# One predicated copy of 512 instead of two of 256 in the sort of a graph network

### What does this kernel compute?

```python
xW = jnp.einsum('ni,rio->rno', x, W)
msgs = xW[etype, src]
seg = etype * N + dst
agg = jax.ops.segment_sum(msgs, seg, num_segments=R * N)
cnt = jax.ops.segment_sum(jnp.ones_like(seg, dtype=x.dtype), seg, num_segments=R * N)
agg = agg / jnp.maximum(cnt, 1.0)[:, None]
agg = agg.reshape(R, N, -1).sum(axis=0)
return agg + x @ root + bias
...
edge_index = jnp.stack([src, dst])
h = jnp.maximum(_layernorm(x, axis=-1), 0.0)
x = x + _L0_gnn_ref(h, L0_gnn_weights, L0_gnn_roots, L0_gnn_biases, edge_index, edge_type_8)
h = jnp.maximum(_layernorm(x, axis=-1), 0.0)
x = x + _L1_gnn_ref(h, edge_index, L1_gnn_weight, L1_gnn_att, L1_gnn_bias)
```

### What was edited?

`other` is a copy of all values with the two halves of each pair exchanged, made by ScalarE with a reversed step. One predicated copy of 512 elements puts it over the values where the mask is set; the mask has one element for each pair, and is read for both halves through a step of zero. The maxima of the keys are now always written ahead of the copy of the values, and the semaphore between the two copies is gone.

```diff
-        kept = st.enter_context(nc.sbuf_tensor("n_kept", [P, FREE // 2], f32))
+        other = st.enter_context(nc.sbuf_tensor("n_other", [P, FREE], f32))
...
+        def in_pairs(t, k):
+            return t.rearrange("p (b h k) -> p b h k", h=2, k=k)
...
                 v.tensor_tensor(swap, ka, kb, ALU.is_gt).then_inc(compared, 1)
                 v.tensor_tensor(low, ka, kb, ALU.min)
-                keys_first = turned or turn or flip is not None
-                if keys_first:
-                    high_keys = v.tensor_tensor(high, ka, kb, ALU.max)
-                    if turn and flip is None:
-                        high_keys.then_inc(asked, 1)
-                    else:
-                        new_keys(high_keys)
-                dve.wait_ge(compared, n + 1)
-                dve.wait_ge(kept_ready, n + 1)
-                v.copy_predicated(va, swap, vb).then_inc(moved, 1)
-                if not keys_first:
-                    new_keys(v.tensor_tensor(high, ka, kb, ALU.max))
+                high_keys = v.tensor_tensor(high, ka, kb, ALU.max)
+                if turn and flip is None:
+                    high_keys.then_inc(asked, 1)
+                else:
+                    new_keys(high_keys)
                 if flip is not None:
...
-                dve.wait_ge(moved, n + 1)
-                v.copy_predicated(vb, swap, kept[:, :].rearrange("p (b k) -> p b k", k=k)).then_inc(settled, 1)
+                dve.wait_ge(compared, n + 1)
+                dve.wait_ge(other_ready, n + 1)
+                swaps = m[:, n % 2, :].rearrange("p (b h k) -> p b h k", h=1, k=k).to_broadcast([P, FREE // (2 * k), 2, k])
+                v.copy_predicated(in_pairs(V[:, :], k), swaps, in_pairs(other[:, :], k)).then_inc(settled, 1)
...
                 of = bank_v if turned else V
-                copied = nc.scalar.activation(kept[:, :].rearrange("p (b k) -> p b k", k=k), halves(of[:, :], k)[0], ACT.Copy)
+                copied = nc.scalar.activation(in_pairs(other[:, :], k), in_pairs(of[:, :], k)[:, :, ::-1, :], ACT.Copy)
                 if turned:
                     copied = nc.scalar.activation(V[:, :], bank_v[:, :], ACT.Copy)
-                copied.then_inc(kept_ready, 1)
+                copied.then_inc(other_ready, 1)
```

More of the change, by code:

```diff
@@ L533, in dst_sort @@
         m = st.enter_context(nc.sbuf_tensor("n_m", [P, 2, FREE // 2], i32))
-        kept = st.enter_context(nc.sbuf_tensor("n_kept", [P, FREE // 2], f32))
-        keyed, compared, moved, settled, kept_ready = sem("n_keyed"), sem("n_compared"), sem("n_moved"), sem("n_settled"), sem("n_kept_ready")
+        other = st.enter_context(nc.sbuf_tensor("n_other", [P, FREE], f32))
+        keyed, compared, settled, other_ready = sem("n_keyed"), sem("n_compared"), sem("n_settled"), sem("n_other_ready")
         asked, keys_turned, values_turned = sem("n_asked"), sem("n_keys_turned"), sem("n_values_turned")
+        def in_pairs(t, k):
+            return t.rearrange("p (b h k) -> p b h k", h=2, k=k)
         def halves(t, k):
-            pairs = t.rearrange("p (b h k) -> p b h k", h=2, k=k)
+            pairs = in_pairs(t, k)
             return pairs[:, :, 0, :], pairs[:, :, 1, :]
@@ L562, in vector @@
                 low, high = halves(K[1 - cur][:, :], k)
-                va, vb = halves(V[:, :], k)
                 swap = m[:, n % 2, :].rearrange("p (b k) -> p b k", k=k)
```

### What does the profiler show before the change?

One profiled execution on the slowest core, in us unless ns is written; L12 is line 12 of the kernel. 1 busy time (PEld: TensorE's weight loads), 2 busy tenths in 40 slices (PEclk: granted clock), 3 DMA queues, 4 the chain that ended last, 5 costly groups with the idle time before them and its releaser, 6 DMA issues. The chain is left out here.

```text
span 4707.2 us, 66271 instructions
## 1 busy us (share of the span) xinstructions
PE 3072.6 (65%) x15675; PEld 2455.6 (52%) x15675; DVE 2673.8 (57%) x8981; ACT 1606.3 (34%) x3704; POOL 3160.6 (67%) x2785
## 2 busy tenths in 40 slices
PE   0136666666565399999666655447777777548786
PEld 0125666444343266666444433346666666447775
DVE  9987776544444278883433333234444444588886
ACT  2247887433333222222211112134555555300000
POOL 0037676777777777664777777867777777327776
PEclk9998988888888788988888888755555555569998
DMA  1027998444444399998334444323333333224443
GB/s 37 0 91 240 304 313 296 45 43 65 64 68 66 34 313 318 348 355 319 51 34 53 63 64 67 40 78 106 103 104 106 106 104 103 67 84 155 153 152 111
DMA packets 345408, 614.88 MB, mean 131 GB/s; under 512 B 63039, under 2 KB 168118, under 8 KB 344886
## 3 DMA queue, kind: packets, MB, share of 16 engines
q0 software_dynamic: 177856, 181.84, 22.1%
q1 hardware_dynamic: 135030, 345.64, 21.3%
q10 hardware_dynamic: 32256, 84.42, 5.3%
HBM read 344.53 MB, written 267.12 MB: 130 GB/s over the span
## 5 line engine op out<-in xcount | busy, mean ns | idle before, releaser
L1351 PE MATMUL ps<-e_Sw,e_hid 128*128 128x512 f32 (+3 forms) x1600 | 650.5, 564 | 545.5 <-ACT e_hid L1318 272.7
L1402 POOL DMA_INDIRECT s_xin<-out,s_gidx x784 | 745.4, 951 | 247.9 <-issue 227.6
L1351 PEld LDWEIGHTS ps<-e_Sw,e_hid 128*128 128x128 f32 x1600 | 369.1, 242 | 830.0 <-ACT e_hid L1318 296.8
L1256 POOL DMA_INDIRECT out<-e_msg,put_i x398 | 629.4, 1581 | 173.7 <-issue 163.2
L1256 POOL DMA_INDIRECT y_scratch<-e_msg,put_i x398 | 618.3, 1554 | 177.7 <-issue 149.8
L1292 DVE TENSOR_SCALAR e_Sw<-ps,key_a,w_a 128x512 f32<-128x512 f32 (+3 forms) x800 | 433.4, 605 | 484.9 <-PE ps L1343 484.4
L1609 POOL DMA_INDIRECT out<-g_msg,g_pidx x392 | 384.4, 981 | 250.5 <-DVE g_msg L1649 134.0
L1331 ACT ACTIVATE e_msg<-ps 128x512 f32<-128x512 f32 x200 | 119.3, 597 | 1055.1 <-DMA out<-e_msg,put_i 609.7
L1434 DVE TENSOR_TENSOR s_hid<-s_xin,bias_bc 128x1024 f32<-128x1024 f32 x98 | 120.8, 1233 | 505.9 <-DMA s_xin<-out,s_gidx 505.9
L1478 PE MATMUL ps<-ident,s_hid 128*128 128x128 f32 x784 | 192.8, 428 | 273.3 <-ACT s_hid L915 273.3
L1486 PE MATMUL ps<-wg,s_hidT 128*128 128x128 f32 x784 | 305.4, 493 | 67.3 <-ACT s_hidT L1459 67.3
(11 more groups left out here) (298 smaller groups left out, 6756.2 us busy)
## 6 DMA issues: line engine op xcount, KB each, us to landing
d_xin<-in_x SPq DMA_DIRECT2D x98, 512.0 KB, 5.9
y_scratch<-d_yo SPq DMA_DIRECT2D x98, 512.0 KB, 4.4
d_xin<-y_scratch SPq DMA_DIRECT2D x98, 512.0 KB, 8.2
d_rin<-in_x SPq DMA_DIRECT2D x98, 512.0 KB, 6.3
out<-d_yo ACTq DMA_DIRECT2D x98, 512.0 KB, 7.7
spool_scratch<-d_grow SPq DMA_DIRECT2D x126, 256.0 KB, 6.5
e_back<-spool_scratch ACTq DMA_DIRECT2D x126, 256.0 KB, 2.7
o_scratch<-s_xin SPq DMA_DIRECT2D x98, 256.0 KB, 2.0
```

Of the source, the lines that this page charges most:

```text
L1256: nc.gpsimd.indirect_dma_start(target, bass.IndirectOffsetOnAxis(ap=put_i[:, t:t + 1], axis=0), msg[b % RING][:, t % U, :], None, compute_ ...
L1351: mm = nc.tensor.matmul(ps[2 + s % 2][:, u * P:GRP], hid[s % 2][:, u, :], Sw[s % 2][:, u, u * P:GRP], start=u == 0, stop=u == U - 1)
L1402: nc.gpsimd.indirect_dma_start(xin[s][:, side * U + u, :], None, rows, bass.IndirectOffsetOnAxis(ap=gidx[s][:, side, u:u + 1], axis=0)).th ...
```

### How long did it take before?

| what | value |
|---|---|
| time, median of 3 runs | 4738.21 us (4706.74 to 4743.35) |
| time of the profiled run | 4709.03 us |
| its span | 4707.2 us |
| granted TensorE clock, mean | 0.786 of full |
| VectorE busy, 16 to 100 us | 83.72 of 84 us |
| VectorE busy, 100 to 180 us | 75.60 of 80 us |
| VectorE busy, 180 to 296 us | 110.47 of 116 us |
| ScalarE busy, 16 to 296 us | 63.8 us |
| TensorE busy, 16 to 296 us | 31.6 us |

### Faster or slower?

New time over old: 0.9938, so faster.

| | before | after |
|---|---|---|
| time, median | 4727.72 us (20 runs, 4706.27 to 4745.39) | 4697.45 us (20 runs, 4677.37 to 4715.3) |
| time of the profiled run | 4709.03 us | 4693.09 us |
| its span | 4707.2 us | 4691.3 us |
| first copy of the sorted keys starts | 293.5 us | 268.3 us |
| first load of the dense phase starts | 297.3 us | 271.4 us |

The ratio of after to before is 0.9938, with a 95% interval of 0.9924 to 0.9951: 29 us less (23 to 36 us). The first load behind the sort starts 25.9 us earlier, and the copying out of its keys 25.2 us; the rest lies in how the waits for the last transposes fall between the two.

A forecast was written before the change was run, and what follows sets the result against it. The prediction took VectorE to bound the destination sort; minus 6, minus 20, plus 3 and minus about 2 us sum to minus 25 us, giving 4713 us, range 4685 to 4742.

The forecast's parts named there:

- Where it acts: Destination sort, 136 compare-and-exchange stages: VectorE is busy nearly throughout, so its savings come off the end one for one.
- One copy of 512 for two of 256 in the other 92 stages: Sort stages with k not 1 or 2: one wide copy holds VectorE 0.60 us, replacing 0.67; minus 6 us.
- The 44 stages with k of 1 and 2: Sort: contiguous wide copy takes 0.60 us instead of 1.00 and somewhat slower neighbours; about 0.45 us each, minus 20 us.
- How the copy walks: Sort, k of 1 or 2: strided values make a predicated copy hold VectorE 0.50 instead of 0.33 us; comparison stays 0.42.
- ScalarE's longer copy fits the stage: Each sort stage: ScalarE's copy grows from 423 to about 630 ns; the chain of 1.40 us fits under 1.60.
- The turns: 14 sort stages after a turn: ScalarE wait grows 0.2 us each, plus 3; lost wait between copies gives back about 2.
- The rival: Sort: mask read twice through zero step slows every wide copy; plus 48 us, ending at 4786; slower by over 1%: 0.04.

### Why was the prediction right, and where its parts were off?

The main cause of the measured 29 us (0.9938 of before) is the order in which the predicated copy writes. In 44 of the 136 stages the distance k is 1 or 2. There each of the two old copies wrote one or two elements and skipped as many, and took 0.72 us instead of about 0.43. The new copy writes 512 elements in a row and holds VectorE for 0.61 us at every k. With one wide copy left but its old strides put back, it held VectorE for 1.08 us at k of 1 and 2, and the sort ended 19.5 us later (first load behind it at 290.9 instead of 271.4 us). With the number of copies put back to two and no gaps, the sort ended only 7.8 us later, at 279.2 us. The two parts, 19.5 and 7.8, come to 27.3 where the whole is 25.9. The difference of 1.4 us holds what the two parts share and what the other edits did: the maxima written ahead, the dropped semaphore and ScalarE's longer copy. No run takes these apart.

A stage lasts from the start of its comparison to the start of the next one. Summed over the sort, from the first comparison to the copying out of the keys, in us:

| stages | how many | before | after | less | expected less |
|---|---|---|---|---|---|
| k of 4 or more, not behind a turn | 80 | 134.8 | 129.3 | 5.5 | 5.4 |
| k of 4 or more, behind a turn | 12 | 27.1 | 23.3 | 3.8 | 0.8, less what the turns cost |
| k of 2 | 21 | 43.9 | 34.2 | 9.7 | 9.5 |
| k of 1, with a flip of signs | 15 | 46.6 | 40.8 | 5.8 | 6.8 |
| k of 1, ahead of a turn, no flip | 8 | 24.0 | 23.4 | 0.6 | 3.6 |
| all | 136 | 276.4 | 251.1 | 25.3 | 25 |

The rows behind it, before and then after: a stage with k of 1 and a flip, from comparison to comparison; the transposes of the keys at the end of a stage with k of 1, and the copying back of the keys; and the last stage with k of 2, from comparison to comparison.

```profile
56.26 0.46 DVE L567 TENSOR_TENSOR n_m<-K_a 128x256 int32<-128x256 f32 x1
...
58.58 0.45 DVE L567 TENSOR_TENSOR n_m<-K_a 128x256 int32<-128x256 f32 x1
...
105.53 1.11 PE L407 MATMUL ps<-ident,K_a 128*128 128x128 f32 x4 [1.06 <-DVE K_a L571]
...
106.78 0.72 DVE L560 COPY K_a<-ps 128x512 f32<-128x512 f32 x1
...
289.13 0.42 DVE L567 TENSOR_TENSOR n_m<-K_a 128x256 int32<-128x256 f32 x1
...
291.20 0.46 DVE L567 TENSOR_TENSOR n_m<-K_a 128x256 int32<-128x256 f32 x1
```

```profile
51.16 0.41 DVE L569 TENSOR_TENSOR n_m<-K_a 128x256 int32<-128x256 f32 x1
...
53.10 0.41 DVE L569 TENSOR_TENSOR n_m<-K_a 128x256 int32<-128x256 f32 x1
...
96.07 1.11 PE L407 MATMUL ps<-ident,K_a 128*128 128x128 f32 x4 [1.06 <-DVE K_a L571]
...
97.22 0.69 DVE L563 COPY K_a<-ps 128x512 f32<-128x512 f32 x1 [0.26 <-PE ps L407]
...
264.39 0.41 DVE L569 TENSOR_TENSOR n_m<-K_a 128x256 int32<-128x256 f32 x1
...
266.01 0.40 DVE L569 TENSOR_TENSOR n_m<-K_a 128x256 int32<-128x256 f32 x1
```

- **Where it acts.** The prediction said that VectorE bounds the sort and that time saved there comes off the end one for one. The first load behind the sort started 25.9 us earlier. With useless VectorE work put behind the sort, which moved that load back by 24.7 us, the ratio rose from 0.9938 to 0.9989, about 24 us, give or take 12. This fits. VectorE does not bound all of the sort, though: at the turns TensorE does, as told below.
- **One copy of 512 for two of 256 in the other 92 stages: minus 6 us.** It expected the copy to hold the engine for 0.60 us; it was 0.61. A plain stage went from 1.68 to 1.61 us, and the 80 such stages gave 5.5 us. The Trainium skill, "VectorE: DVE Perf Modes", section on the TRN2 errata, has 58 cycles plus, without a performance mode, one for each element at 0.96 GHz. An estimate from that is 327 and 594 ns for 256 and 512 elements. The trace agrees within 3%, with 0.335 and 0.61 us, if this is taken from start to start; the durations of one instruction are longer, 0.42 and 0.72 us.
- **The 44 stages with k of 1 and 2: 0.45 us each, minus 20 us.** They gave 16.1 us, and this is the term that was too large. Stages with k of 2 went from 2.07 to 1.61 us, as expected. The 15 with k of 1 and a flip of signs gave 0.36 to 0.41 us each. One reason is that the flip now follows straight on the maxima it reads and waits for them (0.46 us from start to start instead of 0.33), where a predicated copy used to lie between. The eight with k of 1 that lie ahead of a turn and have no flip gave only about 0.07 us each. There TensorE transposes the keys while VectorE moves the values, and VectorE can go on no sooner than it has them: from the start of the transposes to the copying back of the keys it took 1.25 us before (105.53 to 106.78) and 1.15 us after (96.07 to 97.22).
- **How the copy walks.** The prediction put the slow rate down to strides in the predicated copy as such, and gave as a reason that the comparison, with the same strides, stays at 0.42 us. It took that figure from a stage with larger k; the comparison at k of 1 took 0.46 us (56.26). The conclusion holds all the same: comparisons at k of 2 took 0.42 us (289.13), and 0.45 to 0.47 us is what any comparison took right behind a slow copy, also at k of 4 and more. The runs narrow the slow rate to the copy's output. With the data read in jumps of 256 elements and the output without gaps, it stayed at 0.72 to 0.74 us; before the change, the second copy read its data without gaps, wrote in strides, and took 0.72 us for 256 elements. VectorE's minima and maxima write with the same strides in 0.42 us (0.46 behind a slow copy), so it belongs to this instruction. Why, no run here shows. The Trainium skill, "SBUF — State Buffer", section "Door 1: The DMA port swizzle", speaks of lines of 16 bytes, of which two hits or more are needed for the full rate. That four elements in a row are free fits it (0.69 to 0.73 us for the wide copy in the old strides at k of 4 and more). That the output with k of 1 or 2 is slow does not: if the rows begin at a line, both put two fp32 elements into each line of four, and both took 1.29 us in the wide copy. The measurement decides.
- **ScalarE's longer copy fits the stage.** Expected 0.63 us and 0.20 us to spare; measured 0.630 us and, with the signal of 0.11 us counted, about 0.12.
- **The turns: plus 3 us for ScalarE, minus 2 for the wait between the copies.** The wait for ScalarE did not grow: it was 3.7 us over 7 waits and is 3.1 over 14. Instead VectorE reaches the transposed keys earlier than TensorE has them, and that wait went from 3.9 to 7.6 us. The two together, plus 3.1 us, are what was expected, but on another engine. Yet the 12 stages with k of 4 or more behind a turn became 3.8 us shorter, where the prediction's terms came to about nothing. What it left out is that the slow copies ahead of a turn also held up the transposes of the values, for which the stage behind the turn waits. With one wide copy in its old strides these 12 stages took 27.6 us, 4.3 more than after the change, though their own copies took 0.70 to 0.73 us. What the dropped wait between the copies gave by itself, no run shows.
- **The rival.** A mask read twice through a step of zero would have held the wide copy at the slow rate everywhere and ended at 4786 us. No copy took over 0.735 us, at any k, so that step costs nothing that the trace shows.

The forecast of minus 25 us is met by the 25.3 us of the table, in part by luck: the stages with k of 1 and 2 gave 4 us less than expected, and those behind turns gave about as much more. The forecast time, 4713 us, lies 16 us over the measured 4697.45, most of it because it started from a median of three runs, 4738.21, where twenty gave 4727.72. The remaining 3 us between 25.9 and 29 lie inside the interval.

### What carries over to other kernels?

A group whose mean lies well over its median has two kinds of instances; see which stages hold the slow ones, as here 44 with k of 1 and 2, before costing a change by the mean. A saving in the bounding engine is worth its full size only in stages where that engine is the last to finish: in the stages with k of 1 ahead of a turn and without a flip, of the expected 0.45 us only 0.07 were left, as TensorE finished last. Where a masked exchange writes in short runs, let an idle engine make the exchanged copy with the awkward access and let the bounding engine write in a row: this was worth more than halving the number of copies (19.5 against 7.8 us). It asks that the idle engine finish in time, here with about 0.12 us to spare. To judge a change of half a per cent in an early phase, read the start of what follows it, not the span: from the first dense load to the end, the same code took from 4409.9 us (4707.2 - 297.3, before) to 4440.4 us (4736.6 - 296.2, with the delay) in the profiled runs, a spread as large as the change.

### What did the runs show of the hardware?

- A predicated copy that writes runs of one or two fp32 elements with as large a gap took 1.29 us for 512 elements, against 0.69 to 0.73 us in runs of four or more and 0.71 to 0.74 us in a row, and one and two were alike. Jumps of 256 elements in its data cost it nothing (at most 0.744 us), nor did a mask read twice (at most 0.735 us).
- The comparison right behind a slow predicated copy took 0.45 to 0.47 us instead of 0.42, whatever its own strides.
- ScalarE is slowed by its output too, but there one and two elements differed. Copying 512 elements, it took 0.63 us when it exchanged neighbours and wrote in a row, 0.68 us when its output jumped 256 elements after every two, and 1.12 us when it did so after every one. No run gave both engines the same jumps in the output.
